# First loads and instruction orders of a four-block transformer kernel

## The chip, the cores and the metric

The kernel runs as one program on the 8 NeuronCores of a Trainium2 chip. Each core computes 2 of the 16 batch rows and nothing passes between cores. The metric is the device time of the slowest core in microseconds (us). Five engines work side by side and meet only at semaphores: TensorE (PE, with its weight loads PEld), VectorE (DVE), ScalarE (ACT), GpSimd (POOL) and SyncE (SP), which here only issues DMAs. ScalarE can issue DMAs too; it has a queue of its own.

## The reference, cut to what matters

The input x is 16 x 128 tokens x 128 channels. Four blocks follow one another, each a cross attention to a context of 120 rows and then a mixture of experts, both on a layer norm of x and both added to x:

```
x = x + windowed_attention(ctx, norm(x))      # block 0: window of 16 around p_t, times a Gauss curve, tanh
x = x + layer_norm(norm(x) + experts8(norm(x))) * gamma + beta   # gelu, top 2 of 8
x = x + heads16(norm(x), ctx)                 # block 1: 16 heads, tau and delta on the scores
x = x + gated_experts16(norm(x)) + gated shared expert
x = x + heads16(norm(x), ctx)                 # block 2
x = x + experts8(norm(x))                     # relu, top 2 of 8
x = x + heads16(norm(x), ctx)                 # block 3
x = x + experts8(norm(x))                     # gelu, top 2 of 8
```

All experts are computed for all tokens and weighed with a table `comb`, which is zero for those not chosen. Everything is float32.

## The kernel before, in words

Each core holds its two batch rows as two groups, g = 0 and g = 1, of 128 tokens. The program of every engine is a list of steps written out by hand in a fixed order; `hidden(i, g, e, k)` is one quarter k of the first product of expert e of block i for group g, `out_expert` the same of the second, `gelu` the activation between them, `add_expert` the weighing and adding on VectorE. Steps of the two groups and of attention and experts are interleaved, so that TensorE has always something to do while the other engines answer.

**The opening.** Before the experts of block 0 can start (PE line L1201 with psH<-xnT,moeA), the windowed attention runs for both groups. The chain of group 0 is: x arrives; `window_stats` and `window_apply` (L805 to L834, DVE) give the centred x; TensorE transposes it (`window_front`, L1226), ScalarE copies it out; `window_keys` (PE, then ACT at L490) makes the context times W_a; `window_scores` (PE); `window_shift` (L855, L856, DVE) puts in the mask made by `window_mask`; `window_exp` (ACT); `window_align` (DVE, then a transpose on PE at L1242, then a copy on ACT); `window_mix` (PE); `window_tanh` (L519, ACT); `window_add` and `experts_stats` (DVE); a power on GpSimd (L340); `experts_apply` (L814, DVE); `experts_front` (L1361 on PE, then a copy on ACT), and the first `hidden`. The transposes need the identity, which lies in the tile `first` beside the context (`ctxT`), the places (`iota`, `pt`) and W_a and W_c.

**Fillers.** `warm` (8 at the start) and `keep_busy` (L1221) are products whose result nobody reads. There are 40 `keep_busy` in the opening.

**Loads.** The SyncE queue issues in order x of group 0, W_a and W_c, the lengths, x of group 1, the head weights of block 1 without the query part (516 KB), expert 0 (512 KB), `small` (188.5 KB), expert 1, the key rows (184 KB), two 4 KB bias tables, experts 2 and 3, experts 4 and 5 as one, experts 6 and 7 as one, then the query part and later weights. ScalarE issues two loads: context and identity (184 KB, semaphore `ctx_in`), then places (61 KB, semaphore `places_in`). ScalarE's first work, `window_gauss(0)` and `(1)` (L495, L497), waits for `places_in`, and all its later steps stand behind it. VectorE's `window_gauss(0)` and `window_tables` come after `window_apply(0)` and before `window_mask(0)`.

**Function tables.** ScalarE loads a function table when the next function is not in the one at hand; the first GELU (L596) brings such a load.

## Time and profile before

| | us |
|---|---|
| median of 3 runs (168.57 to 169.71) | 169.6 |
| the profiled execution | 168.36 |
| its span (core 3, the slowest) | 166.5 |
| spans of the 8 cores | 165.5 to 166.5 |
| PE busy | 158.9 (95%) |
| PEld busy | 149.2 (90%) |
| ACT busy | 88.9 (53%) |
| DVE busy | 85.2 (51%) |
| POOL busy | 41.3 (25%) |

The span runs from the first to the last instruction of the slowest core; 1.86 us of the profiled execution's time lie around it. An engine that is busy for 95% of the span is the one whose idle stretches must be looked at one by one; the others are read only where TensorE waits for them. In a row of the trace, "128x128 f32 x8" is eight instructions; one float32 product appears as two MATMUL records, a transpose as one.

### The profile page before, as it was taken

To read this page: it belongs to the slowest core of one execution; us is meant where nothing else is said; L and a number is where in the kernel's file an instruction comes from. 1 tells how busy PE (TensorE), PEld (TensorE's weight loads), DVE (VectorE), ACT (ScalarE), POOL (GpSimd) and SP (SyncE) were. 2 spreads that over 40 slices of the span, in tenths; PEclk is the share of its full clock that TensorE was granted. 3 is DMA by queue.
4 is the path that set the end of the run, shared out by engine and by line. 5 is a ranking of instruction groups with operands and counts; after the bars stand their busy time and mean duration, and the time that the engine had idled before them with its cause. 6 is when DMAs were issued, how large, how long until landed. Compare 5 with 4: busy or idle time off the path is not lost.

```text
span 166.5 us, 4946 instructions; the slowest of 8 cores (165.5 to 166.5 us)
## 1 busy us (share of the span) xinstructions
PE 158.9 (95%) x1870; PEld 149.2 (90%) x1870; DVE 85.2 (51%) x272; ACT 88.9 (53%) x243; POOL 41.3 (25%) x124
## 2 busy tenths in 40 slices
PE   7799999999998899997999999999999999999994
PEld 7699999999976788896899999999999999999993
DVE  3585343253737796878665635354544453532221
ACT  3347796664595139045447374654476637634231
POOL 8111613264004742132014700150001320012000
PEclk9999999999999999999999999999999999999999
DMA  5899999869957982000000000000000000000000
GB/s 99 213 269 307 356 305 356 322 229 366 289 248 252 346 315 100 6 0 0 4 0 4 0 4 0 4 2 4 0 4 2 0 0 4 0 4 16 4 0 16
DMA packets 4230, 18.52 MB, mean 111 GB/s; under 512 B 736, under 2 KB 2288, under 8 KB 3568
## 3 DMA queue, kind: packets, MB, share of 16 engines
q1 hardware_dynamic: 3920, 17.97, 33.4%
q10 hardware_dynamic: 288, 0.25, 0.7%
q8 instruction: 15, 0.25, 0.6%
q14 instruction: 7, 0.06, 0.1%
HBM read 18.09 MB, written 0.13 MB: 109 GB/s over the span
## 4 chain that ended last, share of the span: by engine, by line
PE 82%; DVE 6%; ACT 4%; DMA 3%; issue 2%; POOL 1%; ACTq 0%; DVEq 0%; POOLq 0%
PE psH L1201 30%; PE psY L1201 25%; PE psS L1201 20%; DMA first<-in_first 3%; DVE m_pad L904 3%; PE psH L1221 2%; ACT probs L545 2%; PE psM L1201 1%; PE psH L1440 1%; ACT L545 1%; DVE rden L913 1%; PE psS L1285 1%; ACT hT L596 1%; PE psM L1361 1%; DVE gated_h L997 1%
## 5 line engine op out<-in xcount | busy, mean ns | idle before, releaser
L596 ACT ACTIVATE hT<-psH,small 128x128 f32<-128x128 f32 x128 | 37.4, 371 | 22.0 <-PE psH L1201 20.7
L1201 PE MATMUL psH<-xnT,moeA 128*128 128x128 f32 x256 | 36.2, 276 | 0.0
L1201 PEld LDWEIGHTS psH<-xnT,moeA 128*128 128x128 f32 x256 | 32.4, 192 | 0.1
L1201 PE MATMUL psY<-moeA,hT 128*128 128x128 f32 x224 | 32.3, 278 | 0.0
L1201 PEld LDWEIGHTS psY<-moeA,hT 128*128 128x128 f32 x224 | 28.3, 192 | 0.9 <-issue 0.4
L966 DVE SCALAR_TENSOR_TENSOR x<-psY,comb,x 128x128 f32<-128x128 f32 x28 | 9.8, 350 | 22.8 <-PE psY L1201 15.2
L1201 PE MATMUL psH<-xnT,moeB 128*128 128x128 f32 x128 | 19.3, 280 | 0.0
L1201 PE MATMUL psY<-moeB,hT 128*128 128x128 f32 x128 | 18.1, 277 | 0.0
L340 POOL TENSOR_TENSOR rstd_experts<-mv_experts,half 128x1 f32<-128x1 f32 x8 | 4.5, 560 | 54.1 <-DVE mv_experts L808 54.1
L592 ACT ACTIVATE hT<-psH 128x512 f32<-128x512 f32 x16 | 9.6, 598 | 14.5 <-PE psH L1201 12.1
L1201 PEld LDWEIGHTS psH<-xnT,moeB 128*128 128x128 f32 x128 | 16.6, 192 | 0.6
L1201 PEld LDWEIGHTS psY<-moeB,hT 128*128 128x128 f32 x128 | 16.0, 192 | 0.4 <-issue 0.4
L904 DVE TENSOR_REDUCE m_pad<-psS 128x8 f32<-128x960 f32 x12 | 13.5, 1153 | 3.6 <-PE psS L1201 3.5
L545 ACT ACTIVATE probs<-psS 120x1024 f32<-120x1024 f32 x12 | 11.7, 1022 | 4.6 <-PE psS L1201 4.5
L966 DVE SCALAR_TENSOR_TENSOR acc<-psY,comb,acc 128x128 f32<-128x128 f32 x14 | 4.9, 351 | 13.0 <-PE psY L1201 11.7
L1201 PE MATMUL psH<-xnT,gated_w 128*128 128x128 f32 x80 | 10.8, 282 | 0.4 <-DVE gated_h L997 0.2
L1201 PEld LDWEIGHTS psH<-xnT,gated_w 128*128 128x128 f32 x80 | 9.6, 192 | 1.3 <-ACT xnT L484 0.7
L317 POOL TENSOR_TENSOR keys_of<-keys_of,keyrows 128x240 f32<-128x240 f32 x12 | 8.1, 693 | 1.2 <-ACT keys_of L536 1.2
L913 DVE RECIPROCAL rden<-psS 128x128 f32<-128x128 f32 x6 | 5.7, 957 | 4.7 <-PE psS L1201 4.6
L606 ACT ACTIVATE silu<-psH 128x256 f32<-128x256 f32 x10 | 3.8, 384 | 7.0 <-PE psH L1201 7.0
L1201 PE MATMUL psS<-q_shift,keys_of 21*120 21x128 f32 x192 | 6.9, 280 | 0.5 <-DVE q_shift L909 0.5
L1201 PE MATMUL psS<-probs,vaug 120*32 120x128 f32 x192 | 7.2, 275 | 0.1
(175 smaller groups left out, 242.3 us busy)
## 6 DMA issues: line engine op xcount, KB each, us to landing
moeB<-in_moe SPq DMA_DIRECT2D x1, 4096.0 KB, 17.8
moeA<-in_moe SPq DMA_DIRECT2D x1, 4096.0 KB, 16.5
moeA<-in_moe SPq DMA_DIRECT2D x4, 512.0 KB, 8.9
moeA<-in_moe SPq DMA_DIRECT2D x2, 1024.0 KB, 11.9
gated_w<-in_gated SPq DMA_DIRECT2D x1, 1920.0 KB, 19.6
heads<-in_heads SPq DMA_DIRECT2D x3, 516.0 KB, 13.9
heads<-in_heads SPq DMA_DIRECT2D x3, 256.0 KB, 14.9
first<-in_first SPq DMA_DIRECT2D x1, 192.0 KB, 4.5
```

The lines of the kernel that those rows point to most:

```text
L317: pool.tensor_tensor(keys_of[w][:, cols], keys_of[w][:, cols], keyrows[:, 0:GK], ALU.add).then_inc(s["k_done"], 1)
L340: pool.tensor_tensor(rstd[kind][:, cols], mv[kind][:, cols, 1], half[:, cols], ALU.pow).then_inc(s[f"{kind}_rstd"], 1)
L545: act.activation(probs[:, n * 8 * P:(n + 1) * 8 * P], psS[0:KEYS, 2 * n:2 * n + 2, :].rearrange("p j c -> p (j c)"), ACT.Exp, scale=SCALE) ...
L592: act.activation(dst[:, :], bank, ACT.Gelu).then_inc(s["h_ready"], 1)
L596: last = act.activation(dst[:, cols], bank[:, cols], ACT.Relu if i == 2 else ACT.Gelu, bias=b1)
L606: act.activation(silu[:, (n % 2) * 2 * P:(n % 2 + 1) * 2 * P], psH[:, c % 2, 0:2 * P], ACT.Tanh, scale=0.5).then_inc(s["silu_ready"], 1)
L904: dve.reduce_max(m_rows, psS[:, rows_of, 0:NJ * KEYS].rearrange("p r (j k) -> p r j k", k=KEYS), AX_X).then_inc(s["max_ready"], 1)
L913: dve.reciprocal(rden[:, :], ps_den).then_inc(s["rden_ready"], 1)
L966: dve.scalar_tensor_tensor(acc_of(i, g), ps_out(i, g, e), comb[g][:, e:e + 1], xa[g][:, :] if i == 0 and e == 0 else acc_of(i, g), ALU.mul ...
L997: dve.tensor_tensor(gated_h[:, cols], gated_h[:, cols], psH[:, c % 2, 2 * P:4 * P], ALU.mult).then_inc(s["hidden_ready"], 1)
L1201: return pe.matmul(o, l, r, start=start, stop=stop)
L1221: pe.transpose(psH[:, 1, 0:P], still[:, :], ident)
```

## The change

Loads. Places go with the context in one load on ScalarE's queue (245 KB, `ctx_in`); `places_in` is gone; the lengths go from SyncE's to ScalarE's queue, ahead of it. On SyncE's queue x of group 1 thus comes third, then the bias table `b2_0`; the head weights are cut to the key and value parts (320 KB), their biases (132 KB, `biases_in0`) come behind the experts, and so do the key rows and `b2_2`. `small` is cut in two: router and biases of block 0 (24 KB) before expert 1, the rest (164.5 KB, `later_small_in`) after expert 3. Experts 1, 2 and 3 follow one another as single loads.

Orders. In the opening 30 `keep_busy` remain; both `window_keys` come first, the front and scores of group 1 come before the mixing of group 0, and `window_align(1)`, `window_mix_x(1)` and `window_mix(1)` come before the first `hidden` instead of between them. `gelu_table()` is called before `window_align(1)` on ScalarE. `key_blocks` moves from the start of VectorE's list to after the first `add_expert`. Many steps of the later stages change places by a few positions on all four engines.

```
-            sp.dma_start(lens_i[:, :], t["lens"]).then_inc(s["lens_in"], 16)
             sp.dma_start(tok(x, 1), tok(t["x"], 1)).then_inc(s["x_in1"], 16)
-            load(sp, heads[0], "heads0", HEADS["wk"].start, HEADS_N, "heads_in0")
+            sp.wait_ge(s["b2_zeroed"], 2)
+            sp.dma_start(b2_0[0:E8, :], t["b2_0"]).then_inc(s["b2_in0"], 16)
+            load(sp, heads[0], "heads0", HEADS["wk"].start, HEADS["wvT"].stop, "heads_in0")
...
             experts_in(0)
-            sp.dma_start(small[:, :], t["small"]).then_inc(s["small_in"], 16)
-            experts_in(1)
+            load(sp, small, "small", 0, SMALL["b1_0"].stop, "small_in")
+            for n in range(1, 4):
+                experts_in(n)
+            load(sp, small, "small", SMALL["gamma"].start, SMALL_N, "later_small_in")
+            for n in range(4, len(MOE0_FROM) - 1):
+                experts_in(n)
+            load(sp, heads[0], "heads0", HEADS["bv"].start, HEADS_N, "biases_in0")
             load(sp, keyrows, "keyrows", TAU_AT, KEYROWS_N, "keyrows_in")
             load(sp, keyrows, "keyrows", 0, GK, "keyrows_in")
...
+            sp.dma_start(b2_2[0:E8, :], t["b2_2"]).then_inc(s["b2_in2"], 16)
...
@@ ScalarE, head of its list
-            load(act, first, "first", FIRST["ctxT"].start, FIRST["ident"].stop, "ctx_in")
-            load(act, first, "first", FIRST["iota"].start, FIRST_N, "places_in")
+            act.dma_start(lens_i[:, :], t["lens"]).then_inc(s["lens_in"], 16)
+            load(act, first, "first", FIRST["ctxT"].start, FIRST_N, "ctx_in")
...
@@ ScalarE, opening after the change
+            window_front(0)
+            window_keys(0)
+            window_gauss(0)
+            window_keys(1)
+            window_front(1)
+            window_exp(0)
+            window_values()
+            window_align(0)
+            window_gauss(1)
+            window_tanh(0)
+            window_exp(1)
+            gelu_table()
+            window_align(1)
+            experts_front(0, 0)
+            window_tanh(1)
+            for k in range(4):
+                gelu(0, 0, 0, k)
...
@@ VectorE, opening after the change
+            window_stats(0)
+            window_apply(0)
+            window_tables()
+            window_mask(0)
+            window_stats(1)
+            window_apply(1)
+            window_shift(0)
+            window_gauss(0)
+            window_align(0)
+            window_mask(1)
+            window_shift(1)
+            window_add(0)
+            experts_stats(0, 0)
+            window_gauss(1)
+            window_align(1)
+            experts_apply(0, 0)
...
@@ TensorE, opening after the change, behind warm and window_front(0)
+            9 keep_busy, window_keys(0), window_keys(1), 4 keep_busy, window_scores(0),
+            keep_busy, window_front(1), 5 keep_busy, window_scores(1), window_values(),
+            window_mix_x(0), window_align(0), window_mix_x(1), keep_busy, window_mix(0),
+            keys(0), values(0), 7 keep_busy, window_align(1), keep_busy, experts_front(0, 0),
+            2 keep_busy, window_mix(1), 4 hidden, logits(0, 0), 4 hidden, 4 out_expert ...
...
@@ TensorE, start of block 2's experts
             for k in range(4):
                 hidden(2, 0, 0, k)
+            hidden(2, 0, 1, 0)
+            hidden(2, 0, 1, 1)
             logits(2, 0)
-            hidden(2, 0, 1, 0)
             heads_front(1, 1)
-            for k in range(1, 4):
-                hidden(2, 0, 1, k)
-            hidden(2, 0, 2, 0)
-            out_expert(2, 0, 0, 0)
+            hidden(2, 0, 1, 2)
+            hidden(2, 0, 1, 3)
+            for k in range(4):
+                hidden(2, 0, 2, k)
             queries(1, 1)
```

The TensorE part of the opening is told in one list here; the calls are those of the diff, in its order.

## Rows read from the trace of the kernel before

**Rows 1.** all cores, span in us and mean granted TensorE clock

```profile
core 2: 165.5 us, clock 0.999
core 3: 166.5 us, clock 1.000
```

**Rows 2.** stages of core 3: length, busy of PE, PEld, DVE, ACT, POOL, PEclk, DMA share, GB/s

```profile
5.00:14.50 9.50, 8.99 (x68) 8.10 (x68) 6.40 (x26) 4.30 (x17) 1.70 (x4) 1.00 1.00 265
14.50:30.00 15.50, 15.50 (x136) 15.22 (x136) 5.72 (x26) 12.74 (x44) 5.38 (x20) 1.00 1.01 334
...
70.00:90.00 20.00, 18.60 (x243) 16.55 (x241) 14.24 (x44) 9.65 (x27) 4.04 (x12) 1.00 0.01 2
```

**Rows 3.** chain that ended last, core 3, in order of time (start, us, what)

```profile
1.16 4.82 DMA first<-in_first
...
6.00 0.41 ACT gauss L495
```

**Rows 4.** TensorE, core 3, in order of time (start us, us, instruction, idle before)

```profile
1.04 3.57 PE L1201 MATMUL psH<-still 128*128 128x128 f32 x16 [1.04 <-DVE still L789]
5.25 0.30 PE L1226 MATMUL psH<-first,gated_h 128*128 128x128 f32 x1 [0.64 <-DVE gated_h L834]
...
6.14 1.41 PE L1221 MATMUL psH<-first,still 128*128 128x128 f32 x11
7.74 0.48 PE L1201 MATMUL psM<-gated_h 128*128 128x120 f32 x2 [0.19 <-ACT gated_h L490]
8.05 0.82 PE L1201 MATMUL psS<-first 128*120 128x128 f32 x6
...
13.76 0.33 PE L1361 MATMUL psM<-first,xa 128*128 128x128 f32 x1
...
14.56 1.12 PE L1201 MATMUL psH<-xnT,moeA 128*128 128x128 f32 x8
...
17.46 1.13 PE L1201 MATMUL psY<-moeA,hT 128*128 128x128 f32 x8
...
19.69 1.13 PE L1201 MATMUL psY<-moeA,hT 128*128 128x128 f32 x8
```

**Rows 5.** TensorE, core 2, first matmuls of the experts

```profile
13.62 1.12 PE L1201 MATMUL psH<-xnT,moeA 128*128 128x128 f32 x8
```

**Rows 6.** VectorE, core 3

```profile
8.31 0.34 DVE L855 SCALAR_TENSOR_TENSOR gated_h<-psM,rstd_window,outside 128x120 f32<-128x120 f32 x1
...
13.35 0.35 DVE L814 TENSOR_SCALAR xa<-x,mv_experts,rstd_experts 128x128 f32<-128x128 f32 x1
```

**Rows 7.** ScalarE, core 3

```profile
11.44 0.37 ACT L519 ACTIVATE gated_h<-psH,rstd_window 128x128 f32<-128x128 f32 x1 [0.42 <-PE psH L1201]
...
14.41 1.28 ACT L596 ACT_TABLE_LOAD   x1
```

**Rows 8.** GpSimd, core 3, the first mixing weights

```profile
17.50 0.26 POOL L366 TENSOR_SCALAR w<-th 128x1 f32<-128x1 f32 x1 [0.61 <-ACT th L563]
...
18.89 0.20 POOL L374 TENSOR_TENSOR comb<-oh 128x8 f32<-128x8 f32 x1
```

**Rows 9.** SyncE queue, core 3, issues in order of time

```profile
1.63 0.43 SPq L263 DMA_DIRECT2D lens_i<-in_lens  x1
```

**Rows 10.** loads of the tile first (three), core 3, issue to landing

```profile
DMA to landing us min/median/max: 3.0/4.5/4.8
```

**Rows 11.** the same for core 2

```profile
DMA to landing us min/median/max: 2.7/3.4/3.6
```

**Rows 12.** loads of the experts of block 0 (six), core 3

```profile
DMA to landing us min/median/max: 7.5/9.6/13.0
```

**Rows 13.** half-microsecond stretches of core 3, columns as in group 2

```profile
3.00:3.50 0.50, 0.50 (x4) 0.50 (x4) 0.00 (x0) 0.00 (x0) 0.50 (x2) 1.00 1.80 341
...
4.00:4.50 0.50, 0.50 (x4) 0.42 (x3) 0.47 (x4) 0.00 (x0) 0.05 (x1) 1.00 0.03 8
```

**Rows 14.** ScalarE, core 3, the first four activations of block 2

```profile
88.80 1.14 ACT L596 ACTIVATE hT<-psH,small 128x128 f32<-128x128 f32 x4 [1.25 <-PE psH L1201]
```

More of the change, by code:

```diff
@@ L468, in _ @@
             heads_root(2, 0)
+            keys(2, 3)
             heads_bias(2, 0)
@@ L1484, in _ @@
             logits(0, 0)
-            window_align(1)
-            hidden(0, 0, 1, 0)
-            window_mix_x(1)
-            window_mix(1)
-            for k in range(1, 4):
+            for k in range(4):
                 hidden(0, 0, 1, k)
@@ L1509, in _ @@
                 out_expert(0, 0, 3, k)
-            for k in range(4):
+            for k in range(3):
                 hidden(0, 0, 5, k)
             logits(0, 1)
+            hidden(0, 0, 5, 3)
             for k in range(4):
@@ L1554, in _ @@
                 out_expert(0, 1, 3, k)
-            b2(0, 1)
-            maxima(0, 0)
-            hidden(0, 1, 5, 2)
-            out_expert(0, 1, 4, 0)
-            hidden(0, 1, 5, 3)
-            for k in range(1, 4):
-                out_expert(0, 1, 4, k)
+            hidden(0, 1, 5, 2)
+            hidden(0, 1, 5, 3)
+            queries(0, 0)
+            for k in range(4):
+                out_expert(0, 1, 4, k)
+            maxima(0, 0)
             for k in range(4):
@@ L1564, in _ @@
             hidden(0, 1, 7, 0)
-            out_expert(0, 1, 5, 0)
             hidden(0, 1, 7, 1)
-            for k in range(1, 4):
+            for k in range(4):
                 out_expert(0, 1, 5, k)
@@ L1597, in _ @@
             swish(0, 4)
+            output(0, 1, 0)
             den(0, 1, 0)
             den(0, 1, 1)
-            output(0, 1, 0)
+            weigh(0, 0)
             output(0, 1, 1)
-            weigh(0, 0)
             weigh(0, 1)
+            weigh(0, 2)
             project(0, 1)
-            down(0, 0)
-            weigh(0, 2)
-            down(0, 1)
-            down(0, 2)
+            for n in range(3):
+                down(0, n)
             experts_front(1, 1)
@@ L1745, in _ @@
                 hidden(2, 1, 7, k)
-            out_expert(2, 1, 6, 0)
             experts_front(3, 0)
-            for k in range(1, 4):
+            for k in range(4):
                 out_expert(2, 1, 6, k)
-            for k in range(3):
+            for k in range(4):
                 hidden(3, 0, 0, k)
-            logits(3, 0)
             for k in range(4):
                 out_expert(2, 1, 7, k)
-            hidden(3, 0, 0, 3)
-            for k in range(4):
+            hidden(3, 0, 1, 0)
+            logits(3, 0)
+            for k in range(1, 4):
                 hidden(3, 0, 1, k)
@@ L1771, in _ @@
                 out_expert(3, 0, 1, k)
-            hidden(3, 0, 3, 3)
-            for k in range(3):
+            for k in range(4):
                 hidden(3, 0, 4, k)
@@ L1776, in _ @@
                 out_expert(3, 0, 2, k)
-            hidden(3, 0, 4, 3)
+            hidden(3, 0, 5, 0)
             shift(2, 1)
-            for k in range(3):
+            for k in range(1, 4):
                 hidden(3, 0, 5, k)
             scores(2, 1)
-            for k in range(4):
+            out_expert(3, 0, 3, 0)
+            hidden(3, 0, 6, 0)
+            for k in range(1, 4):
                 out_expert(3, 0, 3, k)
-            hidden(3, 0, 5, 3)
             output(2, 1, 0)
@@ L1794, in _ @@
             hidden(3, 0, 6, 2)
-            out_expert(3, 0, 5, 0)
             hidden(3, 0, 6, 3)
-            for k in range(1, 4):
+            for k in range(4):
                 out_expert(3, 0, 5, k)
@@ L1818, in _ @@
                 out_expert(3, 1, 0, k)
-            for k in range(4):
-                out_expert(3, 1, 1, k)
+            hidden(3, 1, 2, 3)
+            out_expert(3, 1, 1, 0)
+            out_expert(3, 1, 1, 1)
             for k in range(4):
@@ L1839, in _ @@
             hidden(3, 1, 6, 1)
+            out_expert(3, 1, 4, 0)
+            out_expert(3, 1, 4, 1)
+            hidden(3, 1, 6, 2)
+            hidden(3, 1, 6, 3)
             out_expert(3, 1, 4, 2)
             out_expert(3, 1, 4, 3)
-            hidden(3, 1, 6, 2)
-            hidden(3, 1, 6, 3)
-            hidden(3, 1, 7, 0)
-            hidden(3, 1, 7, 1)
             out_expert(3, 1, 5, 0)
-            hidden(3, 1, 7, 2)
+            for k in range(3):
+                hidden(3, 1, 7, k)
             for k in range(1, 4):
```

434 lines of the change are left out of this document (208 added, 226 removed).

## The prediction

> **What bounds the kernel now.** I read the spans of all cores first, then the table of stages, the chain that ended last, and last the opening instruction by instruction. In the stages [rows 2] the reader sees TensorE busy for all of 14.5 to 30 us, but for 8.99 of 9.50 us before it, where a good part of the busy time is fillers, and for 18.60 of 20 between 70 and 90. So work on the other engines counts only in the opening and in that middle part. The two cores of [rows 1] end at 165.5 and 166.5, and their first expert matmul starts at 13.62 [rows 5] and 14.56 [rows 4]: both run 151.9 us from there to the end. What starts the experts earlier thus comes out of the time one to one, as long as nothing behind it breaks.
>
> The chain shows what holds the opening on the slowest core: the second load of ScalarE's queue, the places, issued at 1.16 and landed 4.82 later at 5.98; ScalarE's first step starts at 6.00 [rows 3], and the copies that TensorE waits for stand behind it.
>
> I call S the start of `window_shift(0)` (L855), 8.31 on core 3 [rows 6], and c the landing of the merged context load.
>
> **Load order.** The places no longer stand alone, so S depends on c. After c on the new order: a semaphore 0.02; the transpose of group 0, 0.14 (5.25 to the next row of the opening); nine fillers at 1.41/11 = 0.128, so 1.15; two `window_keys` at 0.22 (0.66 for three pairs, 8.05 to 8.71), 0.44; four fillers 0.51; `window_scores(0)` 0.48, and 0.09 until VectorE starts (7.74 + 0.48 to 8.31) [rows 4, 6]. That is 2.83, so S = c + 2.83. VectorE's tables, mask, and statistics of group 1 are about 2.1 us of work behind c and lie beside this, if x of group 1 lands by c + 1.2; it is now issued one place, 0.47 us, earlier, at 1.63, where the lengths stood [rows 9]. ScalarE's copies lie beside the fillers. The two `gauss` steps of group 0 come behind `window_keys(0)`; before, all four stood ahead of everything.
>
> c has no row. The lower bound: the context alone landed 3.0 us after issue [rows 10], 2.7 on core 2 [rows 11]; the merged load is issued at 1.16, 0.44 later, and has 245 instead of 184 KB, so at least 1.16 + 3.0 + 61 KB at 341 GB/s, 0.2, = 4.3. The upper bound is the landing of the places, 5.98: it was issued at the same moment on the same queue, behind as many bytes. Between them lies a hole: from 4.0 to 4.5 the 16 DMA engines of core 3 moved 8 GB/s, after 341 between 3.0 and 3.5 [rows 13]. The new load starts later and so should run into the hole with its last third and end soon after it. I take c = 5.5, nearer to the upper end, because it has that load's queue, bytes and issue time. S = 8.33, no gain: 8.31 was made by the same wait.
>
> By the Trainium skill (DMA: Bandwidth & Descriptors, Queues, rings and completion order) each DMA engine serves the queues in turn, packet by packet, so context and W_a, W_c (192 KB) would move together, 437 KB in 1.3 us at the rate of the row, and the lower bound would hold; this is the second case below.
>
> **From S to the experts.** Before, 6.25 us (8.31 to 14.56), through the tanh at 11.44 [rows 7] and `experts_apply` at 13.35 [rows 6]. The steps of group 0 stay the same. `window_gauss(1)` on ScalarE (0.7) now stands ahead of the tanh, but fits between the copy of the turned `align` and the mix. `window_align(1)` on VectorE stands ahead of `experts_apply(0, 0)` and ends just after the root of GpSimd is there: 0.1 at most. In return five fillers behind `experts_front` become two and one product, and ScalarE copies for group 1 before it copies xnT. I take 6.15: the first `hidden` at 14.48, gain 0.1.
>
> **The first two experts.** From 14.56 to the first `out_expert` at 17.46 were 2.90 us: eight `hidden` quarters (1.78), logits 0.12, and a turn and two products of the window of group 1, which now lie ahead of the experts. Without them TensorE is ready after 1.90, but must wait for four GELUs of 1.14 that can start 1.0 after the first `hidden`: 2.25. The table load of 1.28 [rows 7], which stood between xnT and the first GELU, is moved ahead of `window_align(1)` by `gelu_table()`, where ScalarE waits anyway; if that cover is gone it costs up to 1.28 there. Gain 0.65.
>
> The mixing weights come next. The gate is run after the four GELUs, then GpSimd takes 1.59 from 17.50 to the end of 18.89 + 0.20 [rows 8]; `comb` is ready 4.1 after the first `hidden`, at 18.6, and with `add_expert` (0.35) the second `out_expert` starts at 18.95 against 19.69 [rows 4]. TensorE itself would be there at 18.85, so 0.1 is waited. The gain stands at 0.7.
>
> **Weights for the experts.** Ahead of expert 3 the queue carries 516 + 188.5 + 184 + 4 KB less and 320 + 24 more: 548 KB less, 1.7 us at 334 GB/s [rows 2]; ahead of experts 4 to 7 it is 384 KB, 1.2 us, less. The last of the expert loads landed up to 13.0 after issue [rows 12], and TensorE waited for none. Both exceed 0.7, so the supply keeps its lead. The moved loads: head biases and key rows land about 1.5 us before the time they did not matter at (the first `keys` on ScalarE is moved from expert 3 to group 1); `halves` on GpSimd now waits for the key rows ahead of `weights(0, 1)`, whose result is read only some 5 us later. `b2_0` and its wait on a memset of 0.2 us cost SyncE one issue, 0.43, ahead of the head weights. All these I cost at nothing; if the key rows came after 27 us, `weights(0, 1)` would be late and with it the first `add_expert` of group 1.
>
> **Later orders.** TensorE does the same products. In the start of block 2, `hidden(2, 0, 2, 0)` now comes before any `out_expert`, 2.05 us after the first `hidden`, while its bank is free only after the first four activations, 88.80 + 1.14 [rows 14], 2.34 after it: a wait of 0.2 to 0.3 that was filled before. In the gated block `weigh(0, 2)` is pulled ahead of `project(0, 1)` and waits for VectorE, then `down` runs through: even. For the rest I find neither gain nor loss; bounds -0.5 and +0.5, taken -0.2.
>
> **Sum.** 0.0 (loads) + 0.1 + 0.65 - 0.05 - 0.2 = 0.5 us. The profiled execution, 168.36 (span 166.5 and 1.86 around it), becomes 167.9. It lies 1.2 under the median of the runs shown, 169.6, so the median becomes 169.1.
>
> **Rivals.** (1) The context lands before the hole, c = 4.3 to 4.6: then S is about 7.2, and 1.0 to 1.2 is added: gain 1.6, median 168.0; with a little from the later orders, 167.5. For it speaks core 2, where the last of the three loads took 3.6 [rows 11]; against it that the slowest core sets the time and that the load is issued later. (2) The merged load ends where the places did, 6.0 or later, and the later orders lose 0.5: no change, 169.6 to 169.9. For it speaks that it is the same last byte. (3) Slower: the clock. The `warm` products run at 3.57/16 = 0.223 us a record, the level of 1.2 GHz, the fillers later at 0.128 a transpose, the level of 2.4. TensorE is idle from 4.61 until the identity is there; this was 0.64 [rows 4] and the next transpose still took 0.30. With c = 5.5 it is 0.9, and there are ten fillers fewer. Where that gap is long enough that the clock does not rise, or falls again, the 13 fillers and three products ahead of S take twice as long, 2.3 us: 171.4; it decides from a gap beyond 0.64. The Trainium skill (TensorE: Matmul & The Clock Gate, Part 1) says that the slow state is the default and activity releases it, which allows this. Against it: the gap is a small share of the opening.
>
> **Chances.** Forecast 0.47, rival 1 0.25, rival 2 0.16, rival 3 0.12. About 1% (1.7 us) is what a measurement of this kernel tells from no change. Faster by more: most of rival 1 and a little of the forecast, 0.28; slower by more: rival 3 without its mild half, 0.1; within: 0.62. The range: 167.3 (rival 1 with its extras) to 170.4 (rival 2 with the upper half of the run-to-run spread, 168.57 to 169.71, that the median can take), leaving out rival 3 and the ends.
>
> **What would show it.** The first load of ScalarE's long one landing at 5.5 on the slowest core and S at c + 2.8; the first `hidden` at 14.5; the first `out_expert` about 2.25 behind it and the table load gone from in front of the first GELU; span minus first `hidden` 151.3 to 151.6; a short wait for hT at the start of block 2. Wrong if `hidden` starts before 13.8 (rival 1), if fillers at 5 to 8 us take over 0.2 each (rival 3), if TensorE waits for an expert's load, or if span minus first `hidden` grows.

## The result and the profile after

| | kernel before | changed kernel |
|---|---|---|
| median, us | 169.08 (168.50 to 169.71) | 171.49 (171.02 to 171.87) |
| spans of the 8 cores, us | 165.5 to 166.5 | 167.3 to 169.2 |
| first `hidden` after the start, us | 13.6 to 14.6 | 15.0 to 17.0 |
| span minus first `hidden`, us | 151.9 | 152.2 to 152.3 |
| PE busy on the slowest core, us | 158.9 | 160.3 |

The changed kernel is slower: the ratio is 1.0137, with an interval of 1.0088 to 1.0185. The median of the kernel before is of four runs here, one of them (168.50) not among the three of the table above. The forecast was 169.1 and the range ended at 170.4. What happened has two parts: the merged load landed at 6.1 to 6.9, where rival 2 (chance 0.16) had priced only 6.0, and behind it TensorE ran slowly, which is rival 3 (chance 0.12). No rival had the two together. The slowest core is now core 4, so the rows of after below are of that core and of core 5, the quickest. The same stages on core 4 of the kernel before: first transpose at 5.20, first `hidden` at 14.25, first `out_expert` at 17.14, span 166.1.

The load issues of core 4 in the changed kernel (KB, then us from issue to landing), which answer to [rows 9 to 11]:

```profile
first<-in_first ACTq DMA_DIRECT2D x1, 245.0 KB, 5.3
first<-in_first SPq DMA_DIRECT2D x1, 192.0 KB, 5.1
lens_i<-in_lens ACTq DMA_DIRECT2D x1, 1.0 KB, 2.8
```

and the chain of waits of that core, in order of time (start, us, what), which answers to [rows 3]:

```profile
0.72 0.40 ACTq L484
1.16 5.34 DMA first<-in_first
6.55 0.47 PE psH L1231
```

The merged load is issued at 1.16 and lands at 6.50; TensorE's first transpose stands directly behind it. Before, the context took 2.7 to 3.1 us from its issue at 0.72, depending on the core; now it takes 4.9 to 5.7 from 1.16, so that it lands at 6.1 to 6.9.

TensorE on core 4 (start, us, instruction, idle before), to be read against [rows 4]:

```profile
1.04 3.78 PE L1206 MATMUL psH<-still 128*128 128x128 f32 x16 [1.04 <-DVE still L792]
6.55 0.47 PE L1231 MATMUL psH<-first,gated_h 128*128 128x128 f32 x1 [1.72 <-DMA first<-in_first]
6.81 2.13 PE L1226 MATMUL psH<-first,still 128*128 128x128 f32 x9
...
10.43 0.43 PE L1206 MATMUL psM<-gated_h 128*128 128x120 f32 x2
...
16.98 1.11 PE L1206 MATMUL psH<-xnT,moeA 128*128 128x128 f32 x8
...
19.33 1.16 PE L1206 MATMUL psY<-moeA,hT 128*128 128x128 f32 x8
```

and on core 5:

```profile
6.33 0.33 PE L1231 MATMUL psH<-first,gated_h 128*128 128x128 f32 x1 [1.51 <-DMA first<-in_first]
6.50 1.25 PE L1226 MATMUL psH<-first,still 128*128 128x128 f32 x9
```

The same nine fillers take 2.13 us on core 4 and 1.25 on core 5: 0.237 and 0.139 a piece. From the first transpose to the start of `window_scores(0)` core 4 needs 3.88 us and core 5 needs 2.19, which is 1.7 us. The column of the granted clock shows 1.00 for both, so TensorE's rate is read from these pitches, as the prediction did: low like the warm products, high like the later fillers. Cores 1, 2, 3, 4 and 7 ran the low rate there, cores 5 and 6 the high one.

Core 0 is a third case: it began at the high rate (its transpose took 0.33) and fell to the low one among the nine fillers. Here the column does show it (the last three columns are PEclk, DMA share and GB/s):

```profile
6.86 0.33 PE L1231 MATMUL psH<-first,gated_h 128*128 128x128 f32 x1 [2.16 <-DMA first<-in_first]
...
8.29 1.05 PE L1206 MATMUL psS<-first 128*128 128x120 f32 x4
```

```profile
8.00:10.00 2.00, 2.00 (x12) 2.00 (x11) 0.82 (x4) 1.02 (x4) 0.74 (x2) 0.50 1.00 270
10.00:12.00 2.00, 2.00 (x14) 2.00 (x14) 1.02 (x4) 0.75 (x3) 0.00 (x0) 0.68 0.97 283
```

The granted clock is at 0.50, the level of 1.2 GHz, from about 7.9 to 11.3, and the core's mean over the span is 0.990. Its first `hidden` starts at 16.73, as late as on the cores with the low rate from the start.

On core 4 the span grew by 3.1 us. Of it 1.35 is the later first transpose, 1.7 the low rate behind it (its distance to core 5), 0.35 lies behind the first `hidden`, and 0.3 came back from the shorter path to the experts.

### The profile page after: what moved, and what is told of

It reads as the page before. It is cut to its first block, busy times and chain, and to the rows that moved or that the text cites. A ratio compares the mean times of both kernels' runs of the same rounds, so it can differ in the third digit from the quotient of the medians.

```text
span 169.2 us, 4920 instructions; the slowest of 8 cores (167.3 to 169.2 us)
## 1 busy us (share of the span) xinstructions
PE 160.3 (95%) x1860; PEld 149.9 (89%) x1860; DVE 86.4 (51%) x272; ACT 88.9 (53%) x243; POOL 41.4 (24%) x124
## 4 chain that ended last, share of the span: by engine, by line
PE 73%; issue 8%; DVE 7%; ACT 5%; DMA 3%; POOL 2%; ACTq 0%; DVEq 0%; POOLq 0%
PE psH L1206 28%; PE psY L1206 24%; PE psS L1206 16%; DMA first<-in_first 3%; PE psH L1226 2%; ACT probs L549 2%; ACT hT L600 2%; DVE m_pad L908 1%; DVE rden L917 1%; PE psM L1206 1%; ACT L549 1%; POOL rstd_experts L345 1%; PE psM L1366 1%; DVE gated_h L1011 1%; PE psS L1290 1%
## 5 line engine op out<-in xcount | busy, mean ns | idle before, releaser
L1206 PE MATMUL psY<-moeA,hT 128*128 128x128 f32 x224 | 31.6, 278 | 0.2
L1206 PEld LDWEIGHTS psY<-moeA,hT 128*128 128x128 f32 x224 | 27.8, 192 | 1.4 <-issue 0.7
L1206 PE MATMUL psH<-xnT,moeB 128*128 128x128 f32 x128 | 18.6, 279 | 0.1
L488 ACT ACTIVATE xnT<-psM 128x128 f32<-128x128 f32 x8 | 2.2, 276 | 10.6 <-PE psM L1366 10.6
## 6 DMA issues: line engine op xcount, KB each, us to landing
heads<-in_heads SPq DMA_DIRECT2D x3, 256.0 KB, 14.3
```

The costliest lines, as they stand in the source:

```text
L488: act.activation(dst, src, ACT.Copy).then_inc(s[done], 1)
L1206: return pe.matmul(o, l, r, start=start, stop=stop)
```

## Experiments

Ratios are to the kernel before, run on the same chip in the same batch; its median was 169.92 in the first batch, 168.53 in the second, 169.99 in the third, 168.51 in the fourth. These medians jump because its runs fall in two groups, 168.2 to 169.0 and 169.5 to 170.6; in the upper one single cores end about 1.5 us later, and no profile caught such a core, so the reason stays open. The ratio is not the quotient of the two medians: read the ratios and their intervals, not medians of different batches.

### Which part of the change is slow

**Context first.** The two issues of ScalarE's queue are swapped:

```diff
-            act.dma_start(lens_i[:, :], t["lens"]).then_inc(s["lens_in"], 16)
             load(act, first, "first", FIRST["ctxT"].start, FIRST_N, "ctx_in")
+            act.dma_start(lens_i[:, :], t["lens"]).then_inc(s["lens_in"], 16)
```

> The changed kernel with one exchange: on ScalarE's queue the merged context load is issued first (0.72) and the lengths second (1.16). Theory Q (the context comes late because it is the second issue, behind the lengths' 128 packets of 8 bytes): it lands 0.44 to 1 us earlier, at 4.8 to 5.5 instead of 5.8 to 6.9, TensorE's gap before the first transpose falls from 1.7 to under 1 us, the fillers run near 0.128 again, and the time falls by 1.5 to 2.5 us from the changed kernel's 171.5. Rival H (the hole in the transfers around 4 to 5 us holds whatever is under way): the landing moves by 0.3 at most and the time by under 0.5.

Measured: 168.86, ratio 0.9999 (0.9962 to 1.0035). The context load lands 3.0 to 3.7 us after 0.72, so at 3.7 to 4.4, earlier than the 4.8 to 5.5 that I had expected. On core 4:

```profile
first<-in_first ACTq DMA_DIRECT2D x1, 245.0 KB, 3.4
...
lens_i<-in_lens ACTq DMA_DIRECT2D x1, 1.0 KB, 4.8
```

The whole loss of the changed kernel is gone with this swap, and none of the other parts was touched. Half-microsecond stretches of core 4 show where the bytes went (PE, PEld, DVE, ACT, POOL busy, PEclk, DMA share, GB/s). The changed kernel:

```profile
3.00:3.50 0.50, 0.50 (x4) 0.50 (x4) 0.30 (x2) 0.00 (x0) 0.50 (x2) 1.00 1.31 114
3.50:4.00 0.50, 0.50 (x5) 0.50 (x4) 0.47 (x2) 0.00 (x0) 0.50 (x1) 1.00 1.32 79
4.00:4.50 0.50, 0.50 (x4) 0.50 (x3) 0.13 (x1) 0.00 (x0) 0.46 (x2) 1.00 0.04 17
```

With the context first:

```profile
3.00:3.50 0.50, 0.50 (x4) 0.50 (x4) 0.00 (x0) 0.00 (x0) 0.50 (x2) 1.00 1.05 378
3.50:4.00 0.50, 0.50 (x5) 0.50 (x4) 0.06 (x1) 0.00 (x0) 0.50 (x1) 1.00 1.21 322
4.00:4.50 0.50, 0.50 (x4) 0.50 (x3) 0.43 (x2) 0.00 (x0) 0.06 (x1) 1.00 1.07 135
```

The last two columns are to be read together. In both kernels the DMA engines count as busy between 3 and 4 us, but they moved 0.10 MB in these 1.5 us in the one, 0.42 MB in the other.

The early context brings core 4 almost nothing over the kernel before (first `hidden` at 14.20 instead of 14.25), because the lengths now land last. VectorE waits for them and is busy from there to S, which starts at 8.03, 3.9 us behind the context:

```profile
6.03 0.17 DVE L827 TENSOR_SCALAR w_lo<-first 128x2 f32<-128x2 f32 x1 [1.21 <-DMA lens_i<-in_lens]
```

**The four first loads as before.** Lengths third on SyncE's queue, context and places apart on ScalarE's; all other parts of the change stay:

```diff
-            act.dma_start(lens_i[:, :], t["lens"])...
-            load(act, first, "first", FIRST["ctxT"].start, FIRST_N, "ctx_in")
+            load(act, first, "first", FIRST["ctxT"].start, FIRST["ident"].stop, "ctx_in")
+            load(act, first, "first", FIRST["iota"].start, FIRST_N, "places_in")
```

> The changed kernel with the window's loads as before: lengths third on SyncE's queue, context with identity and places as two loads on ScalarE's queue, places waited for alone. All else new. If the first loads are the whole cause of the late start: identity at 3.7 to 3.9, TensorE's first transpose at 5.0, first expert matmul at 13.3 to 14.3, and the time is 168.5 to 169.3, at or a little under the kernel before (169.1), since the later orders lose 0.4 to 0.9 in the trace. If the opening's new order is itself at fault, the first expert matmul stays beyond 15 and the time over 170.5.

Measured: 168.95, ratio 0.996 (0.9931 to 0.9988). The time is as expected, but the first `hidden` is spread wider, at 13.1 to 16.1 instead of 13.3 to 14.3. The lengths now land as late as 6.8 on some cores, and VectorE waits 0.5 to 2.6 us for them ahead of the mask; on core 3, the last, the nine fillers also ran at the low rate (2.12 us).

**The opening alone.** The loads of before, the new order of the instructions up to the first experts, the old order from there on (with `key_blocks` behind `one_hot(0, 0)`).

> The kernel before with all its loads and its orders from the first two experts on, but with the new opening orders on the four engines (30 fillers, window of group 1 mixed before the experts, the table load moved ahead; key_blocks behind one_hot(0, 0)). If the new opening is good by itself, as my sum has it (0.65 from the two products and the turn that leave the experts' stream, 0.1 from before them), the first expert matmul comes at 13.5 to 14.4 and the time is 168.2 to 168.6. Rival: the ten fillers fewer or VectorE's later tables cost what the rest gives; 169.1 or more.

Measured: 168.52, ratio 0.9947 (0.9917 to 0.9977). Six cores end 151.5 to 151.7 us after the first `hidden`, but cores 0 and 7 only after 152.8 and 152.5. TensorE on core 0 shows what they wait for:

```profile
17.67 1.16 PE L1265 MATMUL psH<-xnT,moeA 128*128 128x128 f32 x8 [0.32 <-DMA moeA<-in_moe]
...
19.69 0.49 PE L1265 MATMUL psH<-xnT,moeA 128*128 128x128 f32 x2 [0.75 <-DMA moeA<-in_moe]
```

With the old rear loads and an earlier start, the experts' weights become late.

**All new loads, context first, old orders from the experts on.**

> All new loads with the context first and the lengths second on ScalarE's queue, the new order of the opening, and the orders of the kernel before from the first experts on, on all four engines (with before's loads this was 151.5 to 151.8 us behind the first hidden on six cores, 152.5 and more on cores 0 and 7, which waited 1.1 us for experts' weights). Theory (the new rear loads matter only where the experts start early, and then they remove that wait): end minus first hidden 151.5 to 151.6 on all eight cores, no wait for moeA, median 167.6. Rival (the wait for experts' weights is the transfer's own and stays, or the key rows behind the experts now come too late for before's early keys): 152.0 or more on some cores, median 168.2 or more.

Measured: 175.86, ratio 1.0352 (1.0336 to 1.0368); span minus first `hidden` 157.4 to 159.8. The rival came, far above its price. On core 1, TensorE and then ScalarE:

```profile
27.82 0.79 PE L1273 MATMUL psY<-moeA,hT 128*128 128x128 f32 x2 [5.64 <-ACT hT L602]
```

```profile
25.74 0.99 ACT L542 ACTIVATE keys_of<-psS,k_bias,of_half 128x240 f32<-128x240 f32 x2 [6.38 <-POOL k_bias L408]
```

ScalarE stands 6.38 us before the first key quarter, since head biases and key rows now travel behind the experts, and the GELUs queue behind it. Within TensorE's wait its granted clock fell to 0.50, at about 26.2, and it rose at about 33.0, which adds to the loss; all eight cores have a mean of 0.98 or 0.99. So the two halves of the change belong together: the rear loads need the keys moved to group 1. I had costed the rear loads at nothing because the keys were moved; that was right, and this is the cost without that cover.

### Why the context lands late

Three variants separate the issue time, what stands ahead in the queue, and what moves beside it.

```diff
@@ changed kernel: context at 1.13, nothing ahead of it in its queue
+            act.wait_ge(s["b2_zeroed"], 2)
             load(act, first, "first", FIRST["ctxT"].start, FIRST_N, "ctx_in")
+            act.dma_start(lens_i[:, :], t["lens"])...
@@ the same, and W_a, W_c behind x of group 1 on SyncE's queue
+            sp.dma_start(tok(x, 1), tok(t["x"], 1))...
             load(sp, first, "first", FIRST["waT"].start, FIRST["wcT"].stop, "wa_in")
@@ kernel before: lengths ahead of the context
+            act.dma_start(lens_i[:, :], t["lens"])...
             load(act, first, "first", FIRST["ctxT"].start, FIRST["ident"].stop, "ctx_in")
```

> The changed kernel, but the context load comes first on ScalarE's queue again and ScalarE waits for a memset of GpSimd before it issues it, so that it is issued at about 1.15 us, as in the changed kernel (1.16), with nothing ahead of it in its queue; the lengths are issued behind it. Theory A (what delays it is the 128 packets of 8 bytes ahead of it in the queue): it lands 3.0 to 4.7 us after its issue as it does when issued at 0.72, so at 4.2 to 5.9, first transpose 4.7 to 6.0, first hidden 13.9 to 15.0, median 168.9 to 169.6. Theory B (the issue 0.44 us later alone, behind the loads of SyncE's queue and in the hole): it lands 4.7 to 5.7 after issue as in the changed kernel, first transpose 6.1 to 6.9, first hidden 15.0 to 17.0, median 170.8 to 171.8.

> As e7_context_later (context load issued at 1.13, nothing ahead of it in its queue), but on SyncE's queue W_a and W_c (192 KB) stand behind x of group 1 (64 KB) instead of ahead of it, so they are issued at 1.63 instead of 1.18. Theory A (the context is late because it moves at the same time as W_a and W_c): it lands 3.5 to 4.5 us after its issue instead of 4.5 to 5.6, first transpose at 4.7 to 5.7, and the median falls by 0.5 us or more below e7_context_later unless W_a then becomes the late one. Theory B (whatever is still under way from about 4.0 us on is held, whichever load it is): it still lands 4.5 to 5.6 us after its issue, first transpose 5.7 to 6.6, median as e7_context_later within 0.4 us.

> The kernel before, with one edit: the lengths are issued first on ScalarE's queue, ahead of the context and the places, instead of third on SyncE's. Theory (what is put ahead of the context is the whole loss, whatever is merged or reordered): the context (184 KB), landed 2.7 to 3.0 after its issue at 0.72 before, now lands 4.5 to 5.5 after its issue at 1.16, the first transpose starts at 5.7 to 6.7 instead of 4.6 to 5.3, fillers on most cores at 0.22 or more, and the median rises by 1.5 to 2.5 us. Rival (the merge with the places makes it late, the lengths cost only their issue slot): the context lands 3.0 to 3.5 after 1.16, first transpose 4.6 to 5.0, the places 0.44 later than before, and the median rises by 0.3 to 0.6 us.

Measured, with the mean over eight cores of the time from the context's issue to its landing:

| | issued | KB | lands after, mean (least to most) | ratio |
|---|---|---|---|---|
| kernel before | 0.72 | 184 | 2.9 (2.7 to 3.1) | 1 |
| context first | 0.72 | 245 | 3.3 (3.0 to 3.7) | 0.9999 |
| issued later, queue empty ahead | 1.13 | 245 | 4.9 (4.5 to 5.4) | 1.0100 (1.0041 to 1.0160) |
| and W_a, W_c behind x | 1.13 | 245 | 4.6 (4.3 to 5.0) | 1.0078 (1.0059 to 1.0097) |
| changed kernel | 1.16 | 245 | 5.3 (4.9 to 5.7) | 1.0137 (1.0088 to 1.0185) |
| kernel before, lengths ahead | 1.16 | 184 | 5.0 (4.2 to 6.0) | 1.0222 (1.0160 to 1.0284) |

Theory B of the first of these experiments holds for the most part, and of the second too: the issue 0.4 us later costs 1.6 us of landing by itself. Each row is one profiled execution. The four profiled executions with the loads of the changed kernel have means of 5.3, 5.7, 5.3 and 5.2, so the further steps of the table, 5.3 against 4.9 for the lengths ahead of the load and 4.9 against 4.6 for the 192 KB beside it, are no larger than that spread: neither is shown, and the ratios of these three kernels overlap too. The step from 3.3 to 4.9 is three times that spread. Merging costs 0.4 at the early place. The last row settles that nothing else of the change is needed: the lengths put ahead of the context make the kernel before slower by 2.2%. It is slower than the changed kernel, because there `key_blocks`, which reads the context, stands ahead of the statistics on VectorE. Core 4 of that run:

```profile
6.42 0.19 DVE L873 TENSOR_REDUCE at_rows<-first 128x5 f32<-128x20 f32 x1 [4.54 <-DMA first<-in_first]
```

```profile
7.86 0.45 PE L1226 MATMUL psH<-first,gated_h 128*128 128x128 f32 x1 [3.03 <-DVE gated_h L834]
...
8.94 2.56 PE L1221 MATMUL psH<-first,still 128*128 128x128 f32 x11
```

VectorE waits 4.54 us for the context and only then takes the statistics, so the transpose starts at 7.86. In the changed order they are done before the context is there. What holds a load that is still under way at about 4 us, these runs don't tell; they tell that the moment of issue weighs more than the bytes or the queue. By the Trainium skill (DMA: Bandwidth & Descriptors, Latency and other measured facts) the memory's access time grows tenfold under high load; all eight cores read at that moment, which would fit, but no run here had fewer cores, so this is not shown.

### How much of it is TensorE's rate

**Twelve warm products instead of eight**, so that TensorE is busy until 6.5 us:

```diff
-            for _ in range(8):
+            for _ in range(12):
                 warm(-1)
```

> The changed kernel with 12 instead of 8 warm products at the start, so that TensorE works until about 6.4 us while it waits for the identity. Theory C (a part of the loss is the clock: 1.7 us of idle leave TensorE at 1.2 GHz until about 9.9): the fillers behind the first transpose run at 0.128 instead of 0.237, the first expert matmul comes 1.2 to 1.9 us earlier at the same landing, the time falls to 169.6 to 170.3. Rival (the landing alone is the cause): no change, 171.5 within 0.3, or slower where warm products overrun the landing.

Measured: 171.85, ratio 1.0161 (1.0085 to 1.0236). In the profile every core's fillers took 0.139 to 0.140 us and the slowest span was 168.4, 0.8 less, but the median was no lower, in another batch than the changed kernel. The records of the runs say why: in three of the five compared, the slowest core ended at 170.0 to 170.2 with a mean granted clock of 0.99, as on core 0 of the changed kernel, while no core at 1.00 ended after 168.8. Both kernels were run again side by side:

> The changed kernel unaltered, as the measure for the next one on the same chip. First hidden at 15 to 17 us by core, end minus first hidden 152.2 to 152.3, median 2.0 to 2.7 us above the kernel before.

> The changed kernel with twelve warm products instead of eight, measured once before: its profile had every filler at 0.139 us and the slowest core 0.8 us shorter, its median was no lower. Theory (the late context lets TensorE's clock stay low, and that is about 1 of the 2.4 us lost): in timed runs on the same chip the median is 0.7 to 1.2 us below the changed kernel. Rival (the timed runs mostly have the high rate anyway, or the context's landing spreads more than the clock costs): equal within 0.3 us or higher.

Measured: changed kernel 171.21, ratio 1.0149 (1.0105 to 1.0193); twelve warm 170.07, ratio 1.0083 (1.0050 to 1.0116), with a core at 0.99 in one of its twelve runs (171.79). TensorE on core 4 of the first and of the second:

```profile
6.33 0.47 PE L1231 MATMUL psH<-first,gated_h 128*128 128x128 f32 x1 [1.50 <-DMA first<-in_first]
6.60 1.70 PE L1226 MATMUL psH<-first,still 128*128 128x128 f32 x7
```

```profile
6.95 0.33 PE L1231 MATMUL psH<-first,gated_h 128*128 128x128 f32 x1 [0.41 <-DMA first<-in_first]
7.11 1.27 PE L1226 MATMUL psH<-first,still 128*128 128x128 f32 x9
```

In the second the context even landed later, and the nine fillers still ended earlier. So the low rate is about 1.1 us of the changed kernel's 2.7 in that batch (171.21 against 170.07 against 168.51), and the lateness itself most of the rest. What decides between the rates is not the length of the gap alone. In the run with the context issued at 1.13 two cores had nearly the same gap; core 0 and then core 3:

```profile
5.68 0.33 PE L1232 MATMUL psH<-first,gated_h 128*128 128x128 f32 x1 [0.86 <-DMA first<-in_first]
5.85 1.25 PE L1227 MATMUL psH<-first,still 128*128 128x128 f32 x9
```

```profile
5.70 0.48 PE L1232 MATMUL psH<-first,gated_h 128*128 128x128 f32 x1 [0.88 <-DMA first<-in_first]
5.97 2.13 PE L1227 MATMUL psH<-first,still 128*128 128x128 f32 x9
```

and with the context first, core 5 ran its nine fillers in 2.13 us with no gap at all. With twelve warm products all sixteen cores of the two profiles started at the high rate; without them the cores differed. A high rate at the transpose may still fall afterwards: six cores of four profiled executions (0 of the changed kernel, 2 of its second run, 2 and 6 with the context issued at 1.13, 0 and 7 of the kernel before with the lengths ahead) have the granted clock at 0.50 from 7.6 to 8.5 on, until 11.1 to 11.9. All six had been idle for 1.8 to 2.8 us before the transpose, but others idle as long had no such fall. The Trainium skill (TensorE: Matmul & The Clock Gate, Part 1) says that the count of slow products varies from run to run with where the monitor stands at the start. Here it varies from core to core within one run, which fits; where the monitor stood, no trace shows.

### What the new orders cost behind the first experts

Both start from the kernel with the context first (span minus first `hidden` 152.2 to 152.3).

**Orders of before from the gated block on, on all four engines.**

> The kernel with the context load first (measured 168.86, end minus first hidden 152.2), and the instruction orders of the kernel before on all four engines from the gated block on; opening and block 0 keep the new orders. Theory (the new orders from the gated block on cost what the stages show: 30.58 us from gated to the second block of experts against 30.18 before): that stage falls to 30.2, end minus first hidden to 151.8, median about 0.4 us lower than with the new orders, 168.4. Rival (the stage is longer because block 0 hands over in another state, such as later keys or a later comb): stage stays 30.5 or more, end minus first hidden 152.1 to 152.4, median as it was.

Measured: 168.07, ratio 0.9934 (0.9901 to 0.9968); span minus first `hidden` 151.7 to 151.8. The first products of the gated block and of block 2, core 4; changed kernel:

```profile
59.64 2.05 PE L1206 MATMUL psH<-xnT,gated_w 128*128 128x128 f32 x16
...
90.22 1.60 PE L1206 MATMUL psH<-xnT,moeB 128*128 128x128 f32 x12
```

old orders from the gated block on:

```profile
56.83 1.16 PE L1273 MATMUL psH<-xnT,gated_w 128*128 128x128 f32 x8
...
87.03 1.16 PE L1273 MATMUL psH<-xnT,moeB 128*128 128x128 f32 x8
```

That stage takes 30.58 us with the new orders and 30.20 with the old ones; the other 0.1 us of the 0.5 lies behind it.

**GpSimd's keys away from `post_apply(0)`.**

```diff
-            post_root(0)
             pair_keys(1)
-            keys(0, 0)
+            post_root(0)
             heads_root(0, 0)
+            keys(0, 0)
```

> The kernel with the context load first, and on GpSimd alone two steps moved: pair_keys(1) ahead of post_root(0), and keys(0, 0) (0.69 us) behind heads_root(0, 0), so that nothing of GpSimd runs beside post_apply(0). Theory (post_apply takes 0.88 us instead of 0.35 because GpSimd's add runs beside it): post_apply 0.35, the 0.28 us that TensorE waits at out_expert(0, 1, 1) gone, end minus first hidden 151.9 to 152.0, median about 0.3 us lower. Rival (VectorE's step is long for a reason of its own, as its operand in PSUM or ScalarE beside it): post_apply stays at 0.8 or more, end minus first hidden 152.2 or above, as the keys come later.

Measured: 168.14, ratio 0.995 (0.9919 to 0.9982); span minus first `hidden` 151.9 to 152.0. VectorE, GpSimd and TensorE's weight loads on core 4 of the changed kernel:

```profile
35.52 0.88 DVE L985 SCALAR_TENSOR_TENSOR x<-post,rstd_post,x 128x128 f32<-128x128 f32 x1 [0.34 <-POOL rstd_post L345]
35.55 0.69 POOL L322 TENSOR_TENSOR keys_of<-keys_of,keyrows 128x240 f32<-128x240 f32 x1
37.31 0.97 PEld L1206 LDWEIGHTS psY<-moeA,hT 128*128 128x128 f32 x8 [0.28 <-issue]
```

and the two steps with the keys moved:

```profile
32.43 0.35 DVE L985 SCALAR_TENSOR_TENSOR x<-post,rstd_post,x 128x128 f32<-128x128 f32 x1 [0.34 <-POOL rstd_post L345]
33.94 0.69 POOL L322 TENSOR_TENSOR keys_of<-keys_of,keyrows 128x240 f32<-128x240 f32 x1
```

The same instruction of VectorE takes 0.88 us beside GpSimd's add and 0.35 without it. `add_expert` is queued behind it, and TensorE's next `out_expert` behind that. By the Trainium skill (SBUF — State Buffer, SBUF: two separate sides) the two engines share a port pair as an exclusive lock, for which a VectorE step with two inputs from this memory contends with a GpSimd step that reads it. The rows agree: both steps are of that kind, and VectorE's ends 0.16 us behind GpSimd's.

### The parts put together

**A candidate**: context first, `pair_keys(1)` and `keys(0, 0)` as above, old orders from the gated block on, and on VectorE the statistics of group 1 ahead of the tables.

> The changed kernel with four repairs: context load ahead of the lengths on ScalarE's queue; on GpSimd pair_keys(1) ahead of post_root(0) and keys(0, 0) behind heads_root(0, 0); the orders of before from the gated block on; and on VectorE the statistics and the centring of group 1 ahead of the tables and mask, since with the context first the lengths land last (5.93 us on core 4) and VectorE idles 1.2 us before them. Theory (the three terms found so far add up): end minus first hidden 151.4 to 151.5 (152.25 - 0.3 - 0.45), S 0.2 to 0.4 earlier on the cores where VectorE stood full from the lengths to S, median 167.5. Rival (they share one cover and don't add): end minus first hidden 151.7, median 168.0.

> The candidate unaltered, as the measure for the one before on the same chip: end minus first hidden 151.4, median 1.3 to 1.9 us below the kernel before.

Measured: 168.13, ratio 0.9918 (0.9888 to 0.9947), and again 167.82, ratio 0.9929 (0.9900 to 0.9958). Span minus first `hidden` is 151.3 to 151.4 on all cores: the two terms of the last section add up. It beats both kernels. The edit on VectorE was never run alone, and nothing of it shows; on core 4 of the first of these runs x of group 1 was the late one, and its statistics started at 6.75:

```profile
1.63 5.09 DMA x<-in_x
```

**The candidate with ten warm products.**

> The candidate (context first, repaired orders; first transpose 4.6 to 5.5 us, four cores with fillers at 0.144 and others at 0.13 to 0.23) with ten warm products instead of eight. Theory (two more products, 0.45 us, bring the rate up on all cores, 9 fillers and 3 products times 0.09 us at most, 1.0 us, and delay the first transpose by at most 0.45 where the context is there at 4.6): slowest first hidden 14.3 instead of 14.8, median 0.2 to 0.4 us below the candidate. Rival (the slowest core is slow by its landing and not by its rate): median as the candidate or 0.1 to 0.4 higher.

Measured: 167.94, ratio 0.9948 (0.9920 to 0.9976): no better than the candidate beside it. The first transposes start at 4.8 to 5.5 instead of 4.7 to 5.3, and cores 1 and 6 still needed 1.84 and 1.69 us for their nine fillers.

**The candidate with the lengths on GpSimd's queue.**

> As e10_candidate, with the lengths issued as the first instruction of GpSimd, on its own queue, instead of second on ScalarE's. Theory (a third queue takes them early without delaying the context): they land at 3.5 to 4.5 us instead of 4.7 to 6.1, VectorE's tables never wait, the context lands as before (3.0 to 4.7 after 0.72), first hidden 13.2 to 14.0, median 0.2 to 0.5 below e10_candidate. Rival (GpSimd's issue takes about a microsecond of its own and delays its memsets, or the packets disturb the context): the context lands later than 4.7, or the zeroed tiles delay the first product; median equal or higher.

Measured: 169.57, ratio 0.9975 (0.9965 to 0.9985); the rival came, in a form that I had not named. Core 0, GpSimd, VectorE, TensorE:

```profile
1.22 0.78 POOL L311 DMA_DIRECT2D lens_i<-in_lens  x1 [0.79 <-POOLq L2172]
...
2.60 2.76 POOL L387 MEMSET vaug<- 120x1024 f32 x3
4.39 1.05 DVE L896 TENSOR_SCALAR gated_h<-x,mv_window 128x128 f32<-128x128 f32 x1
5.59 0.45 PE L1298 MATMUL psH<-first,gated_h 128*128 128x128 f32 x1 [0.76 <-DVE gated_h L896]
```

GpSimd's issue takes 0.78 us, its memsets end at 5.36 instead of 4.05, and VectorE's centring, 0.31 elsewhere, is held until they end. The context had landed by 4.1, yet the first transpose starts at 5.59 on all cores.

That lateness is not the whole cost. Six cores then run the low rate and two the high one, and cores 0 and 4 do so behind the same wait of 0.76 us. Their nine fillers:

```profile
5.83 2.13 PE L1293 MATMUL psH<-first,still 128*128 128x128 f32 x9
```

```profile
5.72 1.30 PE L1293 MATMUL psH<-first,still 128*128 128x128 f32 x9
```

Core 4 has its first `hidden` at 14.36, within the 13.3 to 14.8 of the candidate; core 0 has it at 16.24. So from the same start the low rate costs 1.9 us, more than the 1.4 by which this kernel is slower than the candidate.

## Why the prediction was wrong

**Load order, the bounds of c: the step that failed.** I took c = 5.5 and as upper bound 5.98, the landing of the places [rows 3], "issued at the same moment on the same queue, behind as many bytes". All eight cores lie above it, 6.1 to 6.9. Rival 1, c = 4.3 to 4.6 (the prediction also calls it "the second case below"), did not come on any core. The row was of the same moment, but not of the same situation: the context itself had gone ahead at 0.72 and was through before 4 us, and the places were a small rest. With nothing sent at 0.72 but the lengths, the 245 KB all met the slow stretch that [rows 13] showed; I let only their last third meet it. I priced the moved issue at its own length, "0.44 later"; it measured 0.44 plus 1.6 us of slower landing, and with the lengths ahead 2.0, of which the last 0.4 lies within the spread of such profiles. Why the transfers stall there stays open. The bound should have been left open upwards, since the nearest row was of a load that found the context already through.

**S = c + 2.83: right where TensorE ran the high rate.** Core 5: c is 6.3, S is 8.94, so 2.7. On core 4 it is 10.89 - 6.50 = 4.39. The condition under which it fails, rival 3, was named and priced at 2.3 us for the products ahead of S; the profiles give 1.7 to 1.9 on the cores that had it, and the timed runs 1.1. Its point of decision, a gap beyond 0.64, is no threshold: with 0.76 and with 0.86 to 0.88 us of gap some cores ran the low rate and others the high one. In the changed kernel the gap was 1.3 to 2.2, because c was later than I allowed. That the clock could also fall again behind a fast start, as on core 0, the rival named in passing and did not price apart. Rival 3 hung on c, and its chance was too small because c was.

**From S to the experts: right.** 6.15 predicted, 6.09 on core 4, 6.08 on core 5.

**The first two experts: right to 0.13 us.** From the first `hidden` to the first `out_expert` 2.35 (2.25 predicted, 2.90 before). The table load stands at 14.71 for 1.28 us, ahead of xnT, in idle time. The second `out_expert` starts 4.60 after the first `hidden`; 4.47 was predicted.

**Weights and rear loads: right for this kernel.** TensorE waits for no expert. The experiments show what the two sides would have cost apart: 1.1 us of waits with the old loads; a wait of 5.6 us and a fallen clock with the new loads and the old places of the keys.

**Later orders: wrong in size.** Taken -0.2, with -0.5 as the lower bound; measured -0.5 from the gated block on and -0.3 in block 0, together beyond the bound. The wait for hT at the start of block 2 is there, as forecast, on core 4:

```profile
92.61 0.97 PEld L1206 LDWEIGHTS psH<-xnT,moeB 128*128 128x128 f32 x8 [0.24 <-ACT hT L600]
```

but the gated block, which I had called even, lost 0.4, and the 0.3 in block 0 is a slower VectorE step, of which nothing was priced: I followed GpSimd's moved steps to who waits for them, not to what runs beside them. Span minus first `hidden` was to be 151.3 to 151.6; it was 152.2 to 152.3. With both repaired it is 151.4.

**The sum.** 0.5 us of gain was forecast. The term of the loads, 0.0, turned out at -2.4 to -2.7 with its consequence for TensorE's rate; the others together, +0.5, turned out at zero, as the 0.9999 with the context first shows, where the late lengths take a part of it. Behind the first `hidden` 0.55 was gained by the first `out_expert` (2.90 to 2.35) and 0.8 to 0.9 lost later, so the span minus the first `hidden` grew from 151.9 to 152.2; about 0.3 came from an earlier first `hidden`.

## What to carry to other kernels

In this kernel the first issue of ScalarE's queue was worth far more than its 0.4 us. So put there the load that the first product needs, and what is small and needed later behind it; look then at when the small one lands, as the lengths became the next thing waited for. Try the swap of two such issues alone before anything is built on it. A bound for a moved load has to come from a load that starts when it will start and has its bytes ahead of it, or be left open upwards; and a mechanism that depends on that bound (here TensorE's rate) inherits its uncertainty. A step of GpSimd that is moved is to be held against what VectorE does beside it.

## What the runs showed of the hardware

- A 245 KB load issued at 1.13 us instead of 0.72 took 4.9 instead of 3.3 us to land (means of eight cores, one profile each), with nothing ahead of it in its queue.
- The 1 KB of lengths, 128 rows of 8 bytes, took 4.8 us to land behind the context and 2.8 when issued first (core 4).
- VectorE's `SCALAR_TENSOR_TENSOR` of 128x128 took 0.88 us instead of 0.35 beside an add of GpSimd, and its `TENSOR_SCALAR` 1.05 instead of 0.31 beside a memset. The second was held until the memset ended: with memsets to 5.36 it ended at 5.44 on all eight cores, whether it had started at 4.07 or at 4.39, and in the changed kernel, with memsets to 4.05, at 4.13 on all eight.
- A load issued by GpSimd took 0.78 us of the engine, one issued by ScalarE 0.40.
- TensorE's fillers ran at 0.237 or at 0.139 us a piece on neighbouring cores after equal gaps of 0.86 and 0.88 us, while the column of the granted clock read 1.00 for both. On six other cores, which had started fast behind 1.8 to 2.8 us of idle time, the column fell to 0.50 within 2 us.
